# A transformer block with eight experts on one core: ScalarE's order behind the softmax exponential, VectorE's place for the q bias, and GpSimd's order of dispatch and store

**Trace summary.** The page is one execution under the profiler, slowest core; times in us unless marked ns, Lnnn a source line. Parts: engine busy times, 40 slices in busy tenths (PEclk is TensorE's granted clock), DMA queues, the critical chain, the costliest instruction groups (busy, mean ns, idle before and its releaser), DMA issues. The chain is left out here.

```text
span 708.4 us, 14545 instructions
## 1 busy us (share of the span) xinstructions
PE 566.0 (80%) x3454; PEld 436.5 (62%) x3454; DVE 420.7 (59%) x1988; ACT 381.5 (54%) x1091; POOL 285.5 (40%) x354
## 2 busy tenths in 40 slices
PE   2557445499999999999999999989798999999300
PEld 1334323378787777778777777767666787788200
DVE  2698869686776868677687867756332222221180
ACT  3454435275766757576675756656444444454171
POOL 5232322344535445343544534354372322222171
PEclk9888878599999999999999999999999999999755
DMA  7987781346576656667665665666566666666496
GB/s 236 340 263 217 239 287 57 103 109 157 143 175 149 157 145 159 152 140 169 154 159 144 162 154 130 171 146 168 119 167 137 166 160 159 159 159 156 121 284 123
DMA packets 82496, 118.58 MB, mean 167 GB/s; under 512 B 9824, under 2 KB 45792, under 8 KB 82416
## 3 DMA queue, kind: packets, MB, share of 16 engines
q1 hardware_dynamic: 60000, 85.24, 40.8%
q0 software_dynamic: 22416, 32.40, 24.1%
HBM read 92.16 MB, written 26.88 MB: 168 GB/s over the span
## 5 line engine op out<-in xcount | busy, mean ns | idle before, releaser
L813 PE MATMUL bank<-arena 128*128 128x256 f32 (+1 forms) x852 | 224.5, 386 | 0.9 <-ACT arena L642 0.9
L792 PE MATMUL bank<-gu_wide,xT_buf 128*128 x568 | 177.1, 434 | 1.1 <-ACT xT_buf L637 0.6
L1316 DVE TENSOR_TENSOR arena<-arena,bank 128x256 f32<-128x256 f32 (+1 forms) x213 | 82.4, 387 | 144.6 <-ACT arena L631 143.8
L631 ACT ACTIVATE arena<-bank 128x256 f32<-128x256 f32 (+1 forms) x213 | 77.3, 363 | 154.9 <-PE bank L792 154.7
L813 PEld LDWEIGHTS bank<-arena 128*128 128x128 f32 (+1 forms) x852 | 145.7, 191 | 15.4 <-issue 2.1
L546 POOL DMA_INDIRECT expert_sum<-y_buf,meta x71 | 112.5, 1585 | 20.5 <-issue 12.4
L792 PEld LDWEIGHTS bank<-gu_wide,xT_buf 128*128 128x128 f32 x568 | 103.5, 192 | 17.9 <-issue 1.4
L487 POOL TENSOR_TENSOR ln_std<-ln_var,half 128x2 bf16<-128x2 bf16 x48 | 37.5, 781 | 171.7 <-DVE ln_var L1229 83.2
L642 ACT ACTIVATE arena<-bank 128x128 f32<-128x128 f32 (+1 forms) x426 | 94.1, 277 | 2.4 <-PE bank L801 2.4
L801 PE MATMUL bank<-identf,arena 128*128 128x128 f32 (+1 forms) x426 | 82.0, 274 | 14.3 <-DVE arena L1316 14.3
L523 POOL TENSOR_TENSOR pace<-half 128x1 bf16<-128x1 bf16 x87 | 18.7, 215 | 182.7 <-ACT y_buf L652 132.5
(11 more groups left out here) (193 smaller groups left out, 885.0 us busy)
## 6 DMA issues: line engine op xcount, KB each, us to landing
arena<-in_down_dram SPq DMA_DIRECT2D x213, 256.0 KB, 3.0
gu_wide<-in_gate_up_dram POOLq DMA_DIRECT2D x8, 1024.0 KB, 6.9
arena<-in_gate_up_dram SPq DMA_DIRECT2D x16, 512.0 KB, 5.4
tile_rows<-dispatched SPq DMA_DIRECT2D x71, 65.0 KB
work<-in_base_dram SPq DMA_DIRECT2D x32, 128.0 KB, 2.7
out_dram<-work POOLq DMA_DIRECT2D x16, 256.0 KB
expert_sum<-y_buf SPq DMA_DIRECT2D x16, 256.0 KB, 4.2
gu_narrow<-expert_sum SPq DMA_DIRECT2D x8, 512.0 KB, 7.3
```

Source lines behind the costliest of these rows:

```text
L631: act.activation(gated[k], ps_gu[k][:, 0:w], ACT.Silu).then_inc(s_gated, 1)
L792: last = pe.matmul(ps_gu[k][:, 0:w], x[:, n % 2, q // parts], weights.rearrange("p a n -> p (a n)"), start=(q == 0), stop=(q == CHUNKS * p ...
L813: last = pe.matmul(ps_out, hT[0:size, K % 2, q, :], down_w[0:size, K % DOWN_SLOTS, q * DIM:(q + 1) * DIM], start=(k == 0 and q == 0), stop ...
L1316: dve.tensor_tensor(gated[k], gated[k], ps_gu[k][:, w:2 * w], ALU.mult).then_inc(s_h, 1)
```

**Timings so far.**

| what | value |
|---|---|
| median of 3 runs | 708.39 us (708.17 to 714.72) |
| profiled execution: its own time, its span | 710.15 us, 708.4 us |
| busy over the span: TensorE, VectorE, ScalarE, GpSimd | 80%, 59%, 54%, 40% |
| TensorE busy, 200 to 235 us | 33.70 of 35 us, granted clock 1.00 |
| TensorE busy, 410 to 445 us | 33.13 of 35 us, granted clock 1.00 |
| TensorE busy, 585 to 620 us (remaining tiles) | 35.00 of 35 us, granted clock 1.00 |

**Reference program.**

```python
x = base
x = x + layernorm(attn(layernorm(x), Wq, bq, Wk, bk, Wv, bv, Wo, bo))   # relu on q, k, v and the output
x = x + layernorm(ffn(layernorm(x), router_w, gate_w, up_w, down_w))
# ffn: logits = xf @ router_w.T; the two highest, softmax over the two
#      y_e = (silu(xf @ gate_e.T) * (xf @ up_e.T)) @ down_e.T
#      out = sum over e of combine[t, e] * y_e[t]
```

**Patch.** Three orders change. On GpSimd the four dispatches of a round go ahead of the store of the residual (except in the last round, where they already stood ahead of it). On ScalarE, at place 5 of a round with tiles, the copies of the gated transposes go ahead of the silu, and the eviction of q moves from place 4, where it stood behind the exponential, to place 5 behind that silu. On VectorE the bias and relu of q move from place 5 to place 8.

```diff
 (GpSimd, round_)
                 if has(i, 2):
                     root(2, i - 2)
+                if has(i, 3) and not last_round(i):
+                    dispatch(i - 3, 1 - par)
+                if has(i, 2):
                     pool.wait_ge(s_x1, i - 1)
                     pool.dma_start(out[...], rows(x1)).then_inc(s_x1_saved, 16)
                 if i <= 2:
                     cast_weights(2 * i + 2)
-                if has(i, 3) and not last_round(i):
-                    dispatch(i - 3, 1 - par)
 (ScalarE, tile_third)
+                after_exp = m < GROUPS_IN_ROUNDS and (n, k) == (1, 2)
+                if after_exp:
+                    hidden_in(K - 2, (k + 1) % 3)
                 act.wait_ge(s_gu, K + 1)
                 wait(act, s_hT_ps, K - 2)
                 act.activation(gated[k], ps_gu[k][:, 0:w], ACT.Silu).then_inc(s_gated, 1)
-                if not (isinstance(j, int) and K < 2):
+                if not (isinstance(j, int) and K < 2) and not after_exp:
                     hidden_in(K - 2, (k + 1) % 3)
 (ScalarE, round_)
-                    if p == 4 and has(i, 0):
+                    if p == (5 if runs_tiles(m) else 4) and has(i, 0):
                         wait(act, s_s_ps, 2 * i)
                         act.wait_ge(s_q_ps, i + 1)
                         projection(i, q_sb, ps_q, 0, s_q_raw, s_q)
 (VectorE, round_)
-                    if p == 5 and has(i, 0):
-                        projection(i, par, 0)
...
+                    if p == 8 and has(i, 0):
+                        projection(i, par, 0)
```

**Effect.** The kernel now needs 0.77% less time.

The changed kernel takes 705.13 us (median of 20 runs, 700.53 to 709.49), the kernel before 710.16 us in 20 runs, the three of the table above among them. The ratio is 0.9923, with a 95% interval of 0.9903 to 0.9944: 5.0 us less by the two medians, about 5.5 us by the ratio. The profiled execution took 704.11 us, with a span of 702.3 us.

A forecast was written before the change was run, and what follows sets the result against it. TensorE was taken to set the pace in the rounds with tiles, with both waits gone (16 us) as the bound. About 0.85 us over 11 to 12 rounds, about 10 us, gave 698.5 us, range 692 to 706.

The forecast's parts named there:

- faster by over 1%: Whole kernel: the outcome given a chance of 0.64, against 0.29 for within 1% and 0.07 for slower by over 1%.
- that TensorE sets the pace in the rounds with tiles, and that it stops at two places, 6 and 10: Rounds with tiles: TensorE waits at place 6's transposes, 10.1 us in 11, and place 10's row transposes, 5.9 us in 10.
- so this wait goes: Place 6 transposes: with the copies moved ahead they end about 2 us sooner, removing TensorE's wait of 0.92 us each.
- 0.4 us back at place 7: Place 7: about 0.4 us of the 0.92 us returns, as VectorE's quotients follow a silu only about 0.3 us sooner.
- TensorE, arriving earlier too, waits again, but goes on 0.85 us ahead of before: Place 10 row transposes: rows arrive about 0.85 us sooner; over 11 to 12 rounds that is about 10 us.
- The path to slower: Row loads: the 256 KB store lands beside them; losing 0.8 us in 11 rounds gives 717 us; slower by over 1%: 0.07.

**Why the prediction was right in kind and too large.**

**The main cause.** The kernel became faster because GpSimd dispatches the tokens before it stores the residual. With that order alone it ran at 0.9921 of the time before (0.9883 to 0.9958), against 0.9923 (0.9903 to 0.9944) for the whole change; with ScalarE's and VectorE's new orders alone it ran at 1.0027 (0.9994 to 1.0059). The earlier dispatches let SyncE load the next row tiles sooner, and TensorE's wait at the transposes of these rows (place 10 of the 12 in a round) fell from 4.69 to 1.67 us in ten rounds. Those rounds became 3.1 us shorter in the trace, which is that difference. The same load ahead of the first tile made TensorE wait 3.8 us instead of 4.6 us, and 3.9 us with GpSimd's order alone. Behind the ten rounds the waits at these transposes fell from 6.0 to 4.0 us. Together that is 6.0 us, against 5.0 to 5.5 us in the measured times. With GpSimd's order alone the same sum fell by 4.0 us; a smaller share of the other orders beside it is not excluded by the intervals.

The forecast of 698.5 us put the gain at about 10 us, twice what came. The time of 705.13 us lies inside the range of 692 to 706 us, at its slow end, but as two steps of the sum failed, that says little for the reading behind it; faster by over 1%, the likeliest outcome in the forecast, did not come.

**Right: that TensorE sets the pace in the rounds with tiles, and that it stops at two places, 6 and 10.** Right too that the copies of the gated transposes held the transposes of place 6, and not VectorE's multiply, which the profile named for that wait: moved forward, the copies ended 2.1 us sooner after the exponential's start, and that stop went, while the silu ahead of the multiply came only 0.15 us sooner (2.68 instead of 2.83 us after it; the forecast had 0.3). After the change the transposes began at 211.58 us, ahead of that multiply, which began at 212.08 us.

**Wrong: "so this wait goes", with 0.4 us back at place 7.** The forecast took the wait of 0.92 us at the transposes of place 6 as gained once the copies came first. All of it came back, and at the same place 6, as a stop of 1.08 us; nothing was added at places 7 and 9. The down product at place 6 writes into the single output bank, which ScalarE must first empty by evicting y. That eviction stands behind the evictions of q and k; whatever the order of copies, silu and q ahead of it, ScalarE has the same work to do between the exponential and y. The eviction began 3.83 us after the exponential's start before and 3.85 us after the change, and TensorE took 3.02 us from gate and up to the down product both times. In the kernel before, this second condition was hidden: y's end at about 215.4 us was followed by the down product at 215.49 us, without a stop in the profile, because the transposes ahead of it had already waited. Putting y ahead of q and k removed the new stop of 1.08 us in most rounds, and with it TensorE came to the down product 0.97 us sooner, but 0.80 us of that was lost again at the transposes of the probabilities at place 7, where VectorE's quotients are the next condition. That order took 0.9878 of the time before (0.9838 to 0.9919).

The Trainium skill says on this, in Perfetto Trace Analysis, section Matmuls, that independent groups of matmuls should rotate through different PSUM banks, so that emptying one overlaps the next group. The trace agrees in so far as the stop lies at the one output bank: 11.7 us in 11 waits at the down product, about 1.08 us in most of them, until y is evicted sooner. A second output bank was not tried.

**Wrong, and the term of the sum that was too large: "TensorE, arriving earlier too, waits again, but goes on 0.85 us ahead of before".** The sum counted 0.85 us in each of 11 to 12 rounds, about 10 us, for row loads that come sooner. The shift of the loads was right: they were issued 10.0 us after the exponential's start instead of 11.0 us, a mean over ten rounds, so 1.0 us sooner. But TensorE went on at the row transposes only 0.33 us sooner (13.01 instead of 13.34 us after that start), for two reasons.

First, it did not arrive sooner: its down product at place 9 starts 11.84 us after the exponential's start in both kernels. So it could gain no more than its stop at place 10, 0.47 us a round by the list of waits. With the stops that the list leaves out it is about 0.70 us, an estimate from the way between the down products of places 9 and 10, 3.18 us before and 2.48 us where no stop is left. The sum should have taken the wait as the limit of that term; 0.85 us a round needed both halves of the change to pay. With y evicted first, where TensorE does arrive 0.17 us sooner, it is 0.68 us ahead of before at place 10, twice the 0.32 us of the full change.

Second, the rows took longer from the issue of their load. Where TensorE stopped for them, it went on 2.2 to 2.6 us after the issue in the kernel before, and 2.9 to 3.4 us after it in the five of ten rounds of the changed kernel that still show a stop. In one round these are 2.35 us (221.94 to 224.29 us) and 3.35 us (218.91 to 222.26 us). By the same estimate as above, 0.38 us a round is left at place 10.

**The path to slower did not come; why the rows took longer is not shown.** The forecast feared that the store, now behind the dispatches, would delay the row loads, for 717 us. The rows did take longer, as just said, but less than they gained. Whether the store causes that was not tried. In the round above it was issued at 216.49 us, and by the profile such a store landed 2.6 us later (median), at about 219.1 us, as the row loads had just been issued. A rival, not tried either, is SyncE's load of down weights: it is issued about 8.4 us after the exponential's start in both kernels, and the row loads now follow it after 1.6 us instead of 2.6 us (means of ten rounds). With GpSimd's order alone, in the two stopping rounds where they followed it after 2.1 us or more, TensorE went on 2.3 and 2.6 us after their issue, with the store behind the dispatches as well; that speaks for the rival, but two rounds do not settle it.

**ScalarE's table load is the largest single piece between the exponential and the silu.** It took 1.28 us in every trace. The Trainium skill, in ScalarE: Activation LUTs, section What ACT_TABLE_LOAD costs, gives about 1.28 us for the load and about 1.38 us for a drain with it. The trace agrees with the first and shows no second: the instruction ahead of it was followed by the load at 210.44 us, and the silu began at 211.73 us, as it ended.

**What to carry to other kernels.**

Before counting a wait as gained, list everything that the next few instructions of the waiting engine need, and find when each of those is ready: if the same engine owes two results and only their order changes, the stop moves to the later one. When something arrives sooner at an engine that arrives no sooner itself, the gain ends at about the length of the wait that the profile shows there, and what came sooner may itself take longer. And a split of the change into its halves tells more than its trace: here one half was worth the whole gain, as far as the intervals tell them apart.

**What the runs showed of the hardware.**

The releaser that the profile names for a wait was the instruction that ended last nearby, not the one that held it: the multiply was named for 10.1 us in 11 waits, which vanished when the copies moved, and after that the transposes ran 0.50 us ahead of it. Waits named "issue" at L817 were waits for ScalarE's eviction of y, whose end (213.39 us) lies 0.09 us ahead of the down product's start (213.48 us).
